# Attention on one core: an unsplit fp32 row of maxima, and the 64 pairs of heads written out without a loop

## The diff under test

`big` becomes two buffers of 128 x 2 x 8 x 32 fp32, zero but for the first of each 32 columns, into which VectorE reduces the maxima. The two split operations and the bf16 identity are gone: `row` multiplies `big` with the fp32 identity. In TensorE's order `row` stands ahead of step 4's products in place of behind them; the totals of groups 0 and 1 move from steps 5 and 6 to steps 6 and 7, and those of group 3 of the pair before stand ahead of step 2's products. ScalarE copies the row's two halves in steps 4 and 5, behind x = 1, and its other copies too come one exponential earlier. On all engines the 64 pairs are written out, so every wait has a constant count.

```diff
...
         body(n // depth - 1, b, depth - 1 - b)
+
+
+def rounds_out(depth, n, body):
+
+    assert n % depth == 0
+    for p in range(n):
+        body(p // depth, p % depth, min(n - 1 - p, depth))
 
...
     FIRST = KT - TURN
+    TOTALS = {KT - 2: 0, KT - 1: 1, 0: 2, 2: 3}
     with S.ctx:
         ident = sb("ident", [P, P])
-        identb = sb("identb", [P, P], BF16)
         ones = sb("ones", [P, HD])
...
         pairsum = [S.pair(sb, f"pairsum{h}", [P, L]) for h in range(2)]
-        big = sb("big", [P, 2, KT])
-        parts = sb("parts", [P, 2, KT, HD], BF16)
+        big = S.pair(sb, "big", [P, 2, KT, HD])
         o = S.pair(sb, "o", [P, HALF])
...
         s_memset = sem("s_memset")
-        s_identb = sem("s_identb")
         s_in = [sem(f"s_in{b}") for b in range(DEPTH)]
...
         s_max = sem("s_max")
-        s_mhi = sem("s_mhi")
-        s_mlo = sem("s_mlo")
         s_row = sem("s_row")
...
                     load(*ahead(i, b, 2))
-                if not isinstance(i, int) or i + b > 0:
+                if i + b > 0:
                     store(DEPTH * i + b - 1, (b + 1) % 2)
...
             load(0, 1)
-            rounds_by(DEPTH, sp, NP, step)
+            rounds_out(DEPTH, NP, step)
             store(NP - 1, 1)
...
 
-            nc.gpsimd.memset(parts[:, :, :, :], 0.0).then_inc(s_memset, 1)
+            for par in range(2):
+                nc.gpsimd.memset(big[par][:, :, :, :], 0.0).then_inc(s_memset, 1)
             nc.gpsimd.memset(ones[:, :], 1.0).then_inc(s_memset, 1)
-            pool.wait_ge(s_memset, 2)
+            pool.wait_ge(s_memset, 3)
             for b in range(DEPTH):
...
 
-            rounds_by(DEPTH, pool, NP, step)
+            rounds_out(DEPTH, NP, step)
 
...
 
-            def copy_row(i, b):
+            def copy_row(i, b, c):
 
                 act.wait_ge(s_row, DEPTH * i + b + 1)
-                for c in range(2):
-                    nc.scalar.activation(qst[b][3 * HD:4 * HD, 1, half(c)], zp[tile(1, c), :],
-                                         ACT.Copy).then_inc(s_rowq[1], 1)
+                nc.scalar.activation(qst[b][3 * HD:4 * HD, 1, half(c)], zp[tile(1, c), :],
+                                     ACT.Copy).then_inc(s_rowq[1], 1)
 
...
                 last = None
-                if not isinstance(i, int) or i + b > 0:
+                if i + b > 0:
                     k = DEPTH // 2 * i + b // 2 if b % 2 else DEPTH // 2 * i + b // 2 - 1
...
                         exps(p, kt, x)
-                        if last and (kt, x) == (0, 2):
+                        if last and (kt, x) == (0, 1):
                             copy_o(*last)
-                        if last and (kt, x) == (2, 2):
+                        if last and (kt, x) == (2, 1):
                             copy_z(*last)
-                        if left and (kt, x) == (ROW, 2):
-                            copy_row(*ahead(i, b, 1))
-
-            copy_row(0, 0)
-            rounds_by(DEPTH, act, NP, step)
+                        if left and kt in (ROW, ROW + 1) and x == 1:
+                            copy_row(*ahead(i, b, 1), kt - ROW)
+
+            for c in range(2):
+                copy_row(0, 0, c)
+            rounds_out(DEPTH, NP, step)
             copy_o(NP - 1, 1, NP // 2 - 1)
...
             dve.wait_ge(s_const, 16)
-            dve.wait_ge(s_memset, 2 + DEPTH)
-            nc.vector.tensor_copy(identb[:, :], ident[:, :]).then_inc(s_identb, 1)
+            dve.wait_ge(s_memset, 3 + DEPTH)
 
...
                 if qt == 0:
-                    dve.wait_ge(s_mlo, p)
-                nc.vector.tensor_reduce(out=big[:, :, qt], in_=mx[:, :, :, :].rearrange("p h c k -> p h (c k)"),
+                    dve.wait_ge(s_row, past(p - 1))
+                nc.vector.tensor_reduce(out=big[b % 2][:, :, qt, 0], in_=mx[:, :, :, :].rearrange("p h c k -> p h (c k)"),
                                         axis=AX.X, op=ALU.max).then_inc(s_max, 1)
-
-            def split(i, b):
-
-                p = DEPTH * i + b
-                dve.wait_ge(s_max, KT * (p + 1))
-                dve.wait_ge(s_row, p)
-                nc.vector.tensor_tensor(out=parts[:, :, :, 0], in0=big[:, :, :], in1=big[:, :, :],
-                                        op=ALU.max).then_inc(s_mhi, 1)
-                dve.wait_ge(s_mhi, p + 1)
-                nc.vector.tensor_tensor(out=parts[:, :, :, 1], in0=big[:, :, :], in1=parts[:, :, :, 0],
-                                        op=ALU.subtract).then_inc(s_mlo, 1)
 
...
                         maxima(*ahead(i, b, 1), qt)
-                    split(*ahead(i, b, 1))
                 for qt in range(FIRST):
...
                 maxima(0, 0, qt)
-            split(0, 0)
             copy_row(0, 0)
...
                 maxima(0, 1, qt)
-            rounds_by(DEPTH, dve, NP, step)
+            rounds_out(DEPTH, NP, step)
 
...
             pe.wait_ge(s_const, 16)
-            pe.wait_ge(s_memset, 2 + DEPTH)
-            pe.wait_ge(s_identb, 1)
+            pe.wait_ge(s_memset, 3 + DEPTH)
 
...
                 p = DEPTH * i + b
-                pe.wait_ge(s_mhi, p + 1)
-                pe.wait_ge(s_mlo, p + 1)
+                pe.wait_ge(s_max, KT * (p + 1))
                 pe.wait_ge(s_zo, past(p - 1))
...
                         for c in range(2):
-                            last = nc.tensor.matmul(zp[tile(h, c), t * P:(t + 1) * P], parts[:, h, c * (KT // 2) + t, :],
-                                                    identb[:, :], start=True, stop=True)
+                            last = nc.tensor.matmul(zp[tile(h, c), t * P:(t + 1) * P], big[b % 2][:, h, c * (KT // 2) + t, :],
+                                                    ident[:, :], start=True, stop=True)
                 last.then_inc(s_row, 1)
...
                 nxt = ahead(i, b, 1)
-                before = not isinstance(i, int) or i + b > 0
+                before = i + b > 0
                 for kt in range(KT):
+                    if kt == 2 and before:
+                        totals(p - 1, TOTALS[kt], left)
+                    if kt == ROW and left:
+                        row(*nxt)
                     if kt > 0:
...
                         products(p - 1, (b - 1) % DEPTH, KT - 1)
-                    if kt in (0, 2) and before:
-                        totals(p - 1, 2 + kt // 2, left)
-                    if kt == ROW and left:
-                        row(*nxt)
-                    if kt in (ROW + 1, ROW + 2):
-                        totals(p, kt - ROW - 1, left)
+                    if kt == 0 and before:
+                        totals(p - 1, TOTALS[kt], left)
+                    if kt >= KT - 2:
+                        totals(p, TOTALS[kt], left)
                     for x in (2, 3):
...
                 scores(0, 0, 0, x)
-            rounds_by(DEPTH, pe, NP, step)
+            rounds_out(DEPTH, NP, step)
             products(NP - 1, DEPTH - 1, KT - 1)
```

## The program it belongs to

```python
x = x + 0.5 * ffn(layernorm(x))                 # 32 experts, top 1, with a capacity
# attention: 16 heads of 32, batch 8, length 1024
q, k = rope(xn @ Wq.T + bq), rope(xn @ Wk.T + bk)
v = xn @ Wv.T + bv
scores = einsum('bqhd,bkhd->bhqk', q, k) / sqrt(32)
attn = softmax(scores, axis=-1)
x = x + einsum('bhqk,bkhd->bqhd', attn, v).reshape(B, L, D) @ Wo.T + bo
x = x + 0.5 * ffn(layernorm(x))
```

## The kernel as it stood

| what | us |
|---|---|
| median of 3 executions (5293.94 to 5299.45) | 5297.65 |
| the profiled execution | 5298.74 |
| its span | 5296.9 |
| TensorE (PE) matmul busy | 4559.5 (86%) |
| VectorE (DVE) busy | 3727.4 (70%) |
| ScalarE (ACT) busy | 2326.3 (44%) |
| GpSimd (POOL) busy | 2562.3 (48%) |

### Profiler output for the unedited kernel

How to read it: one execution, slowest core, us unless ns; L and a number is a source line. 1 busy time by engine, 2 the same in 40 slices (tenths; PEclk the granted TensorE clock), 3 DMA queues, 4 the chain that set the end, 5 groups by cost and what they waited for, 6 DMA issues and landing times. The chain is left out here.

```text
span 5296.9 us, 82808 instructions
## 1 busy us (share of the span) xinstructions
PE 4559.5 (86%) x25792; PEld 2900.2 (55%) x25792; DVE 3727.4 (70%) x4809; ACT 2326.3 (44%) x3747; POOL 2562.3 (48%) x1341
## 2 busy tenths in 40 slices
PE   6689999968888588888888888888885775999999
PEld 6678888846666322222222222222223664888888
DVE  6667777667787677777777777777763886777776
ACT  4433333322232155555555555555553443333332
POOL 2334444345665355555555555555554554344443
PEclk9999999979999799999999999999997887999999
DMA  4465555344444633433333334433323654555552
GB/s 134 140 199 174 172 176 169 107 146 151 147 146 136 155 67 88 88 88 84 81 81 86 88 86 88 88 87 81 81 63 105 189 161 124 183 172 177 171 175 90
DMA packets 450425, 664.71 MB, mean 125 GB/s; under 512 B 190336, under 2 KB 191616, under 8 KB 450240
## 3 DMA queue, kind: packets, MB, share of 16 engines
q1 hardware_dynamic: 409280, 596.01, 40.8%
q0 software_dynamic: 40960, 66.65, 4.0%
HBM read 502.77 MB, written 178.33 MB: 129 GB/s over the span
## 5 line engine op out<-in xcount | busy, mean ns | idle before, releaser
L1474 POOL TENSOR_TENSOR att_pairsum<-att_p,att_p 128x1024 f32<-128x1024 f32 x512 | 1204.7, 2375 | 1029.0 <-ACT att_p L1492 550.8
L1547 DVE TENSOR_REDUCE att_big<-att_mx 128x2 f32<-128x2048 f32 x512 | 1174.3, 2293 | 625.5 <-PE att_mx L1601 617.1
L1492 ACT ACTIVATE att_p<-att_st 128x512 f32<-128x512 f32 x2048 | 1141.0, 598 | 914.6 <-PE att_st L1623 840.7
L1623 PE MATMUL att_st<-att_q,att_k 128*128 128x512 f32 x2048 | 907.1, 486 | 89.6 <-ACT att_p L1492 72.4
L1623 PEld LDWEIGHTS att_st<-att_q,att_k 128*128 128x128 f32 x2048 | 351.8, 191 | 810.9 <-ACT att_p L1492 538.3
L1633 PE MATMUL att_op<-att_p,att_v 128*32 128x512 f32 x4096 | 600.9, 661 | 1.6 <-ACT att_p L1492 1.0
L845 DVE TENSOR_TENSOR e_w<-e_raw,e_w 128x2048 fp32r<-128x2048 f32 x192 | 439.4, 2290 | 9.8 <-ACT e_w L840 5.8
L863 ACT ACTIVATE e_sg<-e_gp 128x324 f32<-128x324 f32 x256 | 113.3, 443 | 632.2 <-PE e_up L176 617.3
L840 ACT ACTIVATE e_w<-e_raw 128x2048 fp32r<-128x2048 f32 x192 | 366.4, 1909 | 55.6 <-DMA e_raw<-in_w_gate 47.9
L1601 PE MATMUL att_mx<-att_mk,att_mq 32*128 32x512 f32 x2048 | 264.9, 505 | 124.1 <-DVE att_big L1547 104.5
L899 DVE SCALAR_TENSOR_TENSOR e_xg<-e_yp,e_meta,e_xg 108x512 f32<-108x512 f32 x192 | 144.2, 751 | 314.7 <-PE e_yp L176 314.7
(11 more groups left out here) (146 smaller groups left out, 9013.2 us busy)
## 6 DMA issues: line engine op xcount, KB each, us to landing
e_raw<-in_w_gate SPq DMA_DIRECT2D x64, 1024.0 KB, 5.7
e_raw<-in_w_up SPq DMA_DIRECT2D x64, 1024.0 KB, 9.5
e_raw<-in_w_down SPq DMA_DIRECT2D x64, 1024.0 KB
att_q<-q SPq DMA_DIRECT2D x192, 256.0 KB, 4.1
att_k<-k SPq DMA_DIRECT2D x192, 256.0 KB, 6.2
att_mq<-q SPq DMA_DIRECT2D x128, 256.0 KB, 7.7
r_x<-in_x SPq DMA_DIRECT2D x16, 1024.0 KB
x<-r_base SPq DMA_DIRECT2D x16, 1024.0 KB, 9.7
```

Source lines behind the costliest of these rows:

```text
L1474: nc.gpsimd.tensor_tensor(out=pairsum[h][g % 2][:, :], in0=pr[h][2 * g % RING][:, :], in1=pr[h][(2 * g + 1) % RING][:, :], op=ALU.add).the ...
L1492: nc.scalar.activation(pr[h][kt % RING][:, c * HALF:(c + 1) * HALF], st[c][:, :], ACT.Exp, scale=SCALE).then_inc(s_exp, 1)
L1547: nc.vector.tensor_reduce(out=big[:, :, qt], in_=mx[:, :, :, :].rearrange("p h c k -> p h (c k)"), axis=AX.X, op=ALU.max).then_inc(s_max, 1)
L1623: nc.tensor.matmul(st[c][:, :], kst[b][:, h, kt * P:(kt + 1) * P], qst[b][:, h, c * HALF:(c + 1) * HALF], start=True, stop=True).then_inc( ...
```

## Timing with the edit

Faster: a run takes 5.1% less time than it did.

The kernel after took 5025.04 us in the median (5023.11 to 5027.41), the kernel before 5296.24 us beside it: a ratio of 0.9488, with a 95% interval of 0.9471 to 0.9504. The attention carries nearly all of it. Its first score product starts at 1839.5 us and its last at 3747.3 us, where before they stood at 1843.1 and 4024.1 us: 1907.8 us in place of 2181.0 us, 273 us less, or 4.27 us for each of the 64 pairs. (The two profiled executions, from which these are read, lie 274 us apart, the medians 271 us.)

The account below looks back on a forecast made before the run. TensorE was taken to bound the attention: pauses of 2.8 us and a slow stretch of 1.6 us go, the fp32 row costs 0.8 us, net 3.6 us times 64 pairs, 230 us, giving 5065 us, range 4990 to 5135 us.

Parts of the forecast that it names:

- the removal of the split: On VectorE, ahead of TensorE's row: ends both pauses and the slow stretch, net of the fp32 row 3.6 us a pair.
- TensorE bounds the attention: In the attention, TensorE is busy 440 of 500 us, against VectorE 356, ScalarE 288 and GpSimd 275.
- nearly all of the loss sits around the row: In each pair of heads, TensorE idles 1.64 us ahead of the row and 1.14 us ahead of the next rough product.
- the split causes both pauses, of 1.64 and 1.14 us: VectorE's two split operations, some 2.24 us each, delay the row and the reduction that frees the next rough product's buffer.
- with the split gone both pauses and the slow stretch go, 4.4 us a pair: Around TensorE's row, the row needs only maxima already waited for: pauses of 2.8 us and slow stretch of 1.6 us go.
- the placement is worth a few tenths: In TensorE's order, rows and totals covering waits for exponentials, together with constant counts, may give a few tenths of a microsecond.
- other waits for exponentials would show instead: On TensorE, once rows and totals cover some waits for exponentials, others will appear; no size was given.
- the slow stretch, 1.6 us a pair: Behind TensorE's pauses, products take 1.94 us against 1.06 and totals 1.43 against 1.04; with the scores about 1.6 us.
- the fp32 row costs 1.2 us against 0.41: On TensorE, the row streams as many columns as a total, with four times the instructions: 0.8 us a pair lost.
- constants in place of register counts give little: In the waits of the written-out pairs, constant counts, together with the new placement, may give a few tenths of a microsecond.
- code fetched all along might stall TensorE: In the written-out pairs, code not reused from a loop stalls TensorE, say 4.5 us a pair, about 5355 us; slower: 0.04.

## Looking back

### Why the prediction was right, and which of its steps failed

The main cause of the measured 271 us: TensorE, which bounds the attention, was held up once in every pair of heads around the row of maxima (the row carries the numbers that are subtracted from the scores), and two things did it, each by itself enough to keep most of the loss. One was VectorE's split of the maxima into two bf16 parts, which delayed the row and the next reduction. The other was ScalarE's copies of the row, two together between the exponentials x = 2 and x = 3. The change removes the first and moves the second, and only both together free TensorE, as four kernels with the pairs written out show:

| us | ScalarE and TensorE in the old order | in the new order |
|---|---|---|
| split and bf16 row kept | 5299.0 | 5267.3 |
| unsplit fp32 row | 5251.0 | 5025.0 |

Removing the split alone gives 48 us, the order alone 32 us, both 274 us. The new order has the row ahead of the products, where less of the split's wait is covered; how far that keeps the 32 us small is open, since no kernel had the split with ScalarE's copies alone moved. In the kernel before, the second hold-up lay under the first: while TensorE waited from about 2511.2 to 2512.39 us for VectorE's reduction, ScalarE ran its two copies (2511.67 to 2512.87 us), and of that hold-up a wait of 0.22 us showed:

```profile
2511.67 1.20 ACT L1499 ACTIVATE att_q<-att_zp 32x512 fp32r<-32x512 f32 x2
...
2513.55 0.79 PE L1623 MATMUL att_st<-att_q,att_k 128*128 128x512 f32 x1 [0.22 <-ACT att_p L1492]
```

The time came out inside the forecast because the change moved the copies as well. The forecast gave nearly the whole gain, 230 us, to the removal of the split, which alone is worth 48 us; in this the right number was luck.

- That TensorE bounds the attention, and that nearly all of the loss sits around the row: right. Its idle time fell from 4.07 to 0.92 us a pair, and the pair from 34.1 to 29.8 us, and the other engines stay below it: in 500 us of the kernel after TensorE is busy 484.5 us, VectorE 331, ScalarE 332 and GpSimd 312.
- That the split causes both pauses, of 1.64 and 1.14 us: right as far as it goes. Put back as dead work into the kernel after, with nobody reading its result, it cost 190 us (5214.6 us): a pause of 2.1 us in each of the 52 pairs looked at, ahead of the rough product (the cheap product that VectorE reduces to the maxima), and either a second of 0.9 us or slow products behind the first. That the operations are so long because VectorE is blocked by GpSimd is read from the trace, and no run moved GpSimd's additions: the split's first operation takes 0.23 us at 1827.8 us, where GpSimd is idle, and 2.30 us in the median, beside its additions; over 120 of the 128 split operations of the kernel before end within 0.15 us of the end of an addition. The Trainium skill, "SBUF — State Buffer", section "Who interferes with whom", states that a VectorE instruction with two SBUF inputs contends with a GpSimd instruction that reads SBUF; the trace agrees. The change has VectorE write the maxima out of PSUM in the form in which the row reads them, so no such instruction is left in the pair. The two cases in the kernel before:

```profile
1827.79 0.23 DVE L1555 TENSOR_TENSOR att_parts<-att_big 128x16 bf16<-128x16 f32 x1
...
2505.33 2.30 DVE L1555 TENSOR_TENSOR att_parts<-att_big 128x16 bf16<-128x16 f32 x1
```

- That with the split gone both pauses and the slow stretch go, 4.4 us a pair, and that the placement is worth a few tenths: this step failed. With the split gone, the pairs written out and everything else in the old order the kernel took 5251.0 us; the two pauses had gone, but one of 1.35 us for an exponential had come, with the slow stretch behind it in 41 of 51 pairs. The forecast had said that other waits for exponentials would show instead, and so named this wait, but gave it no price. With ScalarE's copies alone put back to their old places in the kernel after, TensorE's order being the new one, it took 5256.8 us, so it is ScalarE's copies and not TensorE's order that make this wait. Whether TensorE's new order adds anything once the copies are moved was not tried.
- That the slow stretch, 1.6 us a pair, is a matter of the clock and goes with the pauses: right, but it does not follow each pause. The granted clock was 0.64 from 2513.5 to 2518.0 us behind the pauses of before, 0.55 over 3.8 us behind the single pause of 1.35 us, and 1.00 over 60 us of the kernel after, whose longest wait is 0.19 us; eight products take 1.94 us at the lower level (1.2 GHz) and 1.06 at the higher (2.4 GHz). With the split as dead work it stayed at 1.00 over 9 us that hold pauses of 2.09 and 0.93 us. The kernel with the pause of 1.35 us prices the slow stretch by itself: its ten pairs without one take 32.2 us, its others 33.5 to 33.9 us, so 1.3 to 1.7 us. What decides whether the clock falls behind a pause is open. The Trainium skill, "TensorE: Matmul & The Clock Gate", section "What's actually happening", says of the clock that "activity releases the throttle"; the trace agrees as far as slow groups stand behind pauses and nowhere else in the pairs looked at.
- That the fp32 row costs 1.2 us against 0.41: 1.08 us as shown, and 0.90 to the start of what follows, since it overlaps its neighbours. Net, 4.27 us a pair were gained where 3.6 were forecast, which at 64 pairs makes the 40 us between 5065 and 5025 us. Three terms make up most of it. The row costs 0.57 us more than before, start to start (0.90 against 0.33), where 0.8 was put down. The sum had left out the small waits for exponentials in the old pair, of 0.22, 0.19, 0.30 and 0.47 us, of which one of 0.19 us is left: 0.99 us. Against them about 0.6 us are lost behind the rough products, as told in the last section. That makes 4.2 us.
- That constants in place of register counts give little: right in the net, and made of two larger parts. With the loop put back into the kernel after it took 5058.1 us, 33 us or 0.5 us a pair more; with the split and the old order kept, writing the pairs out changed nothing (5299.0 us). Its pair with the loop's turn takes 33.5 to 36.4 us, but its others 29.15 us, 0.67 us less than the 29.82 us of the pairs written out and of its own pairs outside the loop.
- That code fetched all along might stall TensorE: it did not, since of the 63 distances from row to row in the kernel after 61 are 29.80 to 29.84 us (the first is 32.23 us and one is 30.11), while the instruction queues move 3.14 MB in place of 2.04. The Trainium skill, "Runtime: NRT & Kernel Launch", section "Instruction fetch mechanics", says that an engine's sequencer fetches the next page while it executes the current one; the trace agrees in that no stall of that size is seen.

### What to carry to other kernels

When two engines each hold the bounding engine up at the same place, the trace shows only the later of them: ask, of a pause to be removed, what would end last in its stead, by the times at which every other producer delivers. A copy on the engine that feeds the bounding one belongs where that engine waits anyway, not between two results of which the second is needed soon; moving four copies was worth 232 us here (5256.8 to 5025.0). A pause costs more than its length when TensorE's clock falls behind it: 1.35 us of waiting brought 1.94 and 1.87 us for groups of 1.06 and 1.04. It does not fall each time, so compare pairs with and without the slow groups before a pause is priced from one of them.

### What was not expected of the hardware

The kernels whose pairs stand in a loop and wait on register counts start an exponential earlier behind its score product than those that wait on constants: 0.54 us after it (2562.30 to 2562.84 us) with the loop put back into the kernel after, 0.62 us (2509.55 to 2510.17 us) in the kernel after. The same holds in every kernel run: the kernel before, with its loop, has 0.54 us and the six whose pairs are written out 0.62, and in the two with a loop the pairs that stand outside it have 0.62 as well. TensorE's two score products behind a rough product start 0.53 us after it in the one and 0.61 us in the other; eight times 0.08 us makes about the 0.67 us by which the loop's pairs are shorter. What causes the 0.08 us is open, also whether it is the loop or the register counts, which always come together here. The pause at the loop's turn is put down to an exponential that waited for GpSimd's addition (2.20 us at 2570.08 us in that run, where the kernel after waits 0.76 us for it at most in the pair shown); which engine's turn is late was not tried.
